# Scores of the second and third layer on halves of the array's rows, the small attention in columns of its own, and another merge of the streams

**Trace summary.** The page is one execution under the profiler, slowest core; times in us unless marked ns, Lnnn a source line. Parts: engine busy times, 40 slices in busy tenths (PEclk is TensorE's granted clock), DMA queues, the critical chain, the costliest instruction groups (busy, mean ns, idle before and its releaser), DMA issues.

```text
span 1427.0 us, 23823 instructions
## 1 busy us (share of the span) xinstructions
PE 1228.4 (86%) x9238; PEld 722.0 (51%) x9238; DVE 901.3 (63%) x1863; ACT 696.2 (49%) x1678; POOL 336.6 (24%) x349
## 2 busy tenths in 40 slices
PE   8958558789866887689999999955899999999999
PEld 4435235666544665346666676732444332333665
DVE  4788434434545667566776777734557887887475
ACT  2464225765633551055655554422466666666621
POOL 1322450000251211641301041053223351211000
PEclk9978768989887776689999999987999999999998
DMA  8100211432110020213433337321032133000000
GB/s 238 31 1 1 67 49 49 128 105 80 36 31 15 18 75 11 88 66 118 124 91 102 107 107 198 123 65 26 18 80 51 45 91 90 3 3 27 2 8 23
DMA packets 71468, 92.41 MB, mean 65 GB/s; under 512 B 9846, under 2 KB 55670, under 8 KB 69766
## 3 DMA queue, kind: packets, MB, share of 16 engines
q1 hardware_dynamic: 67260, 82.50, 20.4%
q0 software_dynamic: 4096, 8.40, 2.0%
HBM read 62.10 MB, written 28.77 MB: 64 GB/s over the span
## 4 chain that ended last, share of the span: by engine, by line
PE 73%; DVE 11%; ACT 6%; another core or an unknown queue 5%; issue 4%; DMA 0%; SPq 0%; POOL 0%; ACTq 0%; DVEq 0%
PE psB L428 36%; PE psA L428 30%; PE psB L432 5%; PE psA L432 2%; ACT pbuf L1795 2%; ACT pbuf L1709 1%; DVE mx L1462 1%; DVE st L1170 1%; DVE pbuf L1183 1%; DVE arena L1090 1%; ACT L1709 1%; DVE arena L1119 0%; DVE st L1173 0%; DVE pbuf L1191 0%
## 5 line engine op out<-in xcount | busy, mean ns | idle before, releaser
L1795 ACT ACTIVATE pbuf<-psA 128x512 f32<-128x512 f32 (+3 forms) x768 | 351.6, 489 | 256.4 <-PE psA L428 204.3
L1462 DVE TENSOR_REDUCE mx<-psA 128x1 f32<-128x512 f32 (+3 forms) x520 | 326.4, 660 | 103.8 <-PE psA L428 76.3
L428 PE MATMUL psA<-arena 64*64 64x128 f32 (+6 forms) x1504 | 166.4, 306 | 33.5 <-issue 20.3
L1709 ACT ACTIVATE pbuf<-psA,st,rq 128x128 f32<-128x128 f32 x256 | 113.5, 459 | 99.7 <-DVE st L1173 89.5
L428 PE MATMUL psB<-pbuf,arena 128*64 128x128 f32 (+4 forms) x1536 | 138.0, 402 | 16.7 <-ACT pbuf L1721 11.7
L428 PEld LDWEIGHTS psA<-arena 64*64 64x64 f32 (+3 forms) x1504 | 91.7, 146 | 100.1 <-issue 38.5
L428 PE MATMUL psA<-arena,w 96*128 96x512 bf16 (+4 forms) x320 | 113.0, 411 | 1.2 <-issue 0.7
L428 PE MATMUL psA<-w_mdiagT,w_identb 128*128 128x128 bf16 x512 | 110.1, 222 | 0.0
L428 PE MATMUL psB<-xf,wA 128*128 128x128 f32 x624 | 92.6, 293 | 0.8 <-DVE xf L1328 0.8
L1851 POOL CAST arena<-tF 16x512 bf16<-16x512 f32 (+2 forms) x24 | 14.5, 605 | 324.3 <-DVE tF L1471 251.9
L428 PEld LDWEIGHTS psB<-xf,wA 128*128 128x128 f32 x624 | 81.4, 203 | 6.9 <-issue 2.0
(11 more groups left out here) (317 smaller groups left out, 2269.1 us busy)
## 6 DMA issues: line engine op xcount, KB each, us to landing
wA<-in_moe SPq DMA_DIRECT2D x39, 576.0 KB
wA<-in_moe SPq DMA_DIRECT2D x39, 256.0 KB, 3.1
slots_x<-wA SPq DMA_DIRECT2D x20, 256.0 KB, 3.7
slots_y<-tH SPq DMA_DIRECT2D x18, 256.0 KB, 3.6
wA<-slots_x SPq DMA_DIRECT2D x15, 256.0 KB, 3.9
arena<-stack1k SPq DMA_DIRECT2D x4, 768.0 KB, 7.6
arena<-stack2k SPq DMA_DIRECT2D x8, 384.0 KB, 7.0
stack1q<-arena SPq DMA_DIRECT2D x4, 384.0 KB, 3.6
```

The source lines that it names most:

```text
L428: return pe.matmul(out, lhsT, rhs, start=start, stop=stop, skip_group_check=True)
L1462: dv.tensor_reduce(m[:, t, h:h + c], maxb(lay, b, n)("mx", lay, b, n)[:, 0:c * k].rearrange("p (c k) -> p c k", c=c), AX.X, ALU.max) \
L1709: a = ac.activation(sm[:, k, :], S[:, P * k:P * k + P], ACT.Exp, bias=st[:, 4 + k:5 + k], scale=rq(b)[:, 4 * h + k, kv, x:x + 1], accum_ou ...
L1795: ac.activation(pb(lay, b, s, j)[:, 0:T - q0_], scoreb("ex", lay, b, s, j)[:, 0:T - q0_], ACT.Exp, bias=0.0, scale=1.0) \
```

**Timings so far.**

- time, median of 3 runs: 1414.93 us (1413.4 to 1420.77)
- profiled execution, its own time: 1428.82 us
- its span in the trace: 1427.0 us
- TensorE matmul busy: 1228.4 us (86%), 9238 matmuls
- TensorE weight load busy: 722.0 us (51%)
- VectorE busy: 901.3 us (63%)
- ScalarE busy: 696.2 us (49%)
- GpSimd busy: 336.6 us (24%)
- share of TensorE in the chain that ended last: 73%
- maxima, VectorE reduction of 128x512 and smaller from psA: 520 of them, 326.4 us
- exponentials, ScalarE from psA: 768 of them, 351.6 us
- mean granted TensorE clock: 0.9

**Computes.**

```python
def _L1_attn_ref(x, ...):          # second layer: causal; two half heads of 4 for each of 16 heads
    q = _apply_rotary(_rms_norm(q), cos, sin) * q_gain
    k = _apply_rotary(_rms_norm(k), cos, sin)
    ...
    mask = jnp.tril(jnp.ones((seqlen, seqlen), dtype=bool))[None, None]
    a1 = _causal_attn(q1, k1, v1, scale, mask)
    a2 = _causal_attn(q2, k2, v2, scale, mask)
    y = jnp.concatenate([a1 - lp * a2, a1 + lp * a2], axis=-1)
    return y @ Wo.T

def _L2_attn_ref(x, ...):          # third layer: 16 heads of 8, no mask
    scores = jnp.einsum('bhqd,bhkd->bhqk', Q, K) / np.sqrt(Hd).astype(jnp.float32)
    attn = jax.nn.softmax(scores, axis=-1)
    ...

x = x + _L0_attn_ref(xn, ...) + _L0_ffn_ref(xn, ...)   # _L0_ffn_ref: a small attention over the
xn = _layernorm(x, axis=-1)                            # 4 blocks, then 8 experts
x = x + _L1_attn_ref(xn, ...) + _L1_ffn_ref(xn, ...)   # experts
xn = _layernorm(x, axis=-1)
x = x + _L2_attn_ref(xn, ...) + _L2_ffn_ref(xn, ...)   # low-rank experts
xn = _layernorm(x, axis=-1)
x = x + _L3_attn_ref(xn, ...) + _L3_ffn_ref(xn, ...)
```

**Modification.**

- The 96 stacked rows of a head become 48, in rows 0 to 47 or 64 to 111 of the array, with the 6 or 3 rows of maxima behind them (48 or 112 on). In the second layer the half is `h // 16`, in the third `h % 2`. Keys of the third layer are no longer padded with zeros to both groups, so GpSimd's clearing of them goes. Rows beyond those named are not used.
- The order of the heads in `mx` and `ex` is set so that neighbouring matmuls alternate between the halves.
- A causal mask of 128 rows becomes two matmuls of 64 rows on the half of its score: of 64 columns each in `mx`, of 64 and 128 columns in `ex`.
- The small attention's q, k and v lie in the columns of the experts' weights `wA` and in other free columns of `av`; the second block's clearing of `kk[1]` moves from `q0` to `k0`, with fewer waits in front of it.
- MERGE is another string of the same twelve streams.

```diff
+        kvq = [wA[:, T * k:T * k + T] for k in range(7)] + [av[:, 8752:9264]]
+        qkv = [[kvq[b], kvq[4 + b], av[:, 16384 + T * b:16896 + T * b]] for b in range(NB)]
-        qkv = av[:, 9728:15872].rearrange("p (b a c) -> p b a c", b=4, a=3)
-        HR = {1: 108, 2: 102}
+        HM = {1: 6, 2: 3}
+        def half_of(lay, h):
+            return h // 16 if lay == 1 else h % 2
+
+        def rows_of(lay, h, with_max):
+            o = 64 * half_of(lay, h)
+            return slice(o, o + 48 + (HM[lay] if with_max else 0))
+
+        def turn(lay, j):
+            return (0, 2, 1, 3)[j] if lay == 1 else j
...
             def mx(lay, b, n):
...
                 for h, t, o in tops_of(lay)[n]:
                     k = (t + 1) * P if CAUSAL[lay] else T
-                    m = mm(bank[:, o:o + k], HQ[lay][i][0:96, h % 8, t * P:(t + 1) * P], HK[lay][i][0:96, kof(lay, h), 0:k],
+                    r = rows_of(lay, h, False)
+                    m = mm(bank[:, o:o + k], HQ[lay][i][r, qof(lay, h), t * P:(t + 1) * P], HK[lay][i][r, kof(lay, h), 0:k],
                            True, not CAUSAL[lay])
                     if CAUSAL[lay]:
-                        m = mm(bank[:, o + k - P:o + k], mdiagT, identb, False, True)
+                        r = rows_of(lay, h, False).start
+                        r = slice(r, r + 64)
+                        for c in range(2):
+                            e = o + k - P + 64 * c
+                            m = mm(bank[:, e:e + 64], W["mdiagc"][r, c, :], W["identc"][r, c, 64 * c:64 * c + 64], False, c == 1)
...
             def ex(lay, b, s, j):
...
-                g, _ = tile_of(lay, n)[j]
+                g, _ = tile_of(lay, n)[turn(lay, j)]
                 q0_, bank, causal = kb * P if CAUSAL[lay] else 0, scoreb(*u), CAUSAL[lay]
-                m = mm(bank[:, 0:T - q0_], HK[lay][i][0:HR[lay], kof(lay, g), kb * P:(kb + 1) * P],
-                       HQ[lay][i][0:HR[lay], g % 8, q0_:T], True, not causal)
+                r = rows_of(lay, g, True)
+                m = mm(bank[:, 0:T - q0_], HK[lay][i][r, kof(lay, g), kb * P:(kb + 1) * P],
+                       HQ[lay][i][r, qof(lay, g), q0_:T], True, not causal)
                 if causal:
-                    m = mm(bank[:, 0:P], identb, mdiagT, False, True)
+                    r = slice(r.start, r.start + 64)
+                    for c in range(2):
+                        w = 64 * c + 64
+                        m = mm(bank[:, 0:w], W["identc"][r, c, :], W["mdiagc"][r, c, 0:w], False, c == 1)
...
             def q0(b, p):
-                if b == 1 and p == 0:
-                    for t in range(4):
-                        dv.wait_ge(*ln_xc.at("h2", t))
-                    dv.wait_ge(*bo_done.at(3))
-                    dv.memset(kk[1][:, :, 0:64], 0.0).then_inc(*zeroed1.up())
...
             def k0(b, kv):
+                if (b, kv) == (1, 0):
+                    dv.wait_ge(*bo_done.at(3))
+                    dv.wait_ge(*bx_mm.at(0))
+                    dv.memset(kk[1][:, :, 0:64], 0.0).then_inc(*zeroed1.up())
...
-            def clr(lay, b):
-                if lay == 2:
-                    po.wait_ge(*(pv_mm.at(1, b + 1, 31) if b else wo_mm.at(3, 1)))
-                    po.memset(HK[2][b].rearrange("p g c -> p (g c)").bitcast(F32), 0.0).then_inc(*kz_done.up(b))
```

More of the change, by code:

```diff
@@ L33 @@
[L33 to L37, removed]
@@ L48 @@
[L48 to L52, removed]
+    "12a2ca3lclc2lclcl5clc2l2clclcl4cl2cl3cl2clclc2l2clb3cb2cjb3cb2jbcjbj2cjcjc2j2c3j2cbc2jcb2cjbj2c2j2cb"
@@ new lines @@
+    "j2cj2cjbcl2jcj5cbjcjcj3cjlj3cljljlblj2lbljlj3l2j2bl2c2jljljc2l2jcljc2j3lc2jb2j2bcjcj3cj2c2l5cbjbj2cj"
+    "2c2jcb2c2jcjc2jcj2bjcj3c3jb4cj2c2lcj3c2jbjc2j4cjc3bcj4cjl3cj2cjcjcbj2c4j3cj2cjcb2jb5cj2c2j3c3lj4lclj"
+    "lcjclclcjclclcjcjc5lblbcbj2cjcjcbc2j3cj2cj2c2bjl2jljl2jbljljbljbljcjlajb2l2jal4jb3jljlbjljl2jbj2lbac"
+    "3jbjajbl4jcl4jl3jc2b2j2d2b2jd2jbjbdjajdjb2jdb5jdb3jb2jc2jajb3jdj3ba3jc3jbejejebja2je3j2e3jej2ejae2j3"
+    "ej2eac2ea2ea2e2c2ecec9ec16ec3ed2ed2ece2dbebebdbe2bek2bebebe2bck2bk2bdbekebcbebebekebcbebk2e2be2bk2bd"
@@ new lines @@
+    "cbebkbebekeb2e2bebebkcdbkebec2beke2bec2bk2b2ebckcdcbcbecbcb2ebcb2kbebdbkcbckebcebebdbeb2cbeke2bekb2e"
+    "3bekbk2e2bcebebdbdbkbebecbke2becb2ek2bek2bc2bdbk2bebekbebeb2ecke2cbebcec2kbdebe2bebceb2e2bk2ed2bcebk"
+    "be2bebkebkbebebcebek2ebkebe2bc2bekbcbc2eckckdbkbebebckbebe2kbebe2cb2ebck2b2ecebcbcebk2bcebk2cec2bekb"
+    "ebebkbcbebcebke2bebk3c2becbebecbebekebecbde2be2kceceb3cbk2b2ceck2b2cebebecbkebcke2becebcbece2bkbe2be"
+    "b2kbe2bcbebcbekbebekb2ebdbkbcebc2bcbkebk2be2bcebkcbeb2cebkbecbebe2ckce2bckbe2cbecebcece2bcdke2beb2eb"
@@ new lines @@
+    "ebke2be2kbcb2ebceb4c2e5cb2ebekcbec3be2kbebcbebekebecbcbkc2bcbdbcbkdb2ebkbebebk2ekeb2c2b2e2ceckb2cecb"
+    "2ck2ekcb2eb3cece2cke2bebebeke2bece2bekbekebebcbc2e2bckdebcebckecb2e2cb2cbekecbdecbcbk2b2ecbckb2ebke2"
+    "becebeckebebebekebe2bebebcbebke2be2cbk2ebckce2cbe3cebck2bebeceb2cebk2bcecbebe2ceck2ece2bekc2e2cekcbe"
+    "cbeb2ck2ceb3ce4bke4bkbebebeb2e2bke2bekbek2bebebebekeb4e2bk3bebeb2ebekebkbk2b2e2be2bkbkbcebe2bek2bcab"
+    "ebek2bcbke2bk2e3be2bebk2bkbcackbkebabe2bkcd2k2bd2bk2bk2bd2bdk2bak2bkb2e2bebekbcbe3bk2babkbe2ba2bkdk2"
@@ new lines @@
+    "bc2bebekbebebk2b2ebke2bkbebebebkbebe2b2k2b2e4bekebedke2becbk2be2b2e2bk2bk2bebebebebkc2b2ekbebkbebe2b"
+    "kbebkb2ebe2bke2bekebekebe2bebebd2b2e2kbebe2be3bek2babebkdkbebekbebe2be3bekbek2b2ke2baebke2bkek2bea2e"
+    "2bkbebaebebekbebekebe2b2k3beb2ebd2bedk2beb2ebk2e2bed2b2ekebebdbebe2kebdebk2eba2bedebebkebebek2ebebkb"
+    "ebebk2ebabebebd2e2bkbebedbebekbebekebebk2ekbebek2e2bkbebekebebebe2b2ebkb2ebekbebekebebc2beke2bekebeb"
+    "e2bebedkbe2b2eke2b2eke2bkb2ebe2b2e2bekbebab2eke2bebk2e2bebebek2b2edekbekb2e2be2b2e2bek2ekebebkebebke"
@@ L55 @@
+    "2bekb2ebke2bekebebe2b2e2becke2beke2bcekbekbeb2e2bebecbekebeae2bece2bkbebk2b2ekebebkebeba2b2eke2beabe"
+    "becke2b2e2bekebe2bebekbebekbebebebkbebekb2ebc2e2bkbebkebek2b2ekb2ceckfe2beckbebebae2bekbeabebcgebkbc"
+    "2be2kebec2bebfg2bgakcf2bkgacg2b2f2bkf2bkc2bf2bkg2bf2bkbgbfg2bk2bk2bfk2bk2bfg2bgf2bk2bga2bg2khckg2hkc"
+    "fkhgahfahafghifh2chc2ic2hcicgcicici2chicich2chcicicih2ch3ci2ci2ci2ci2c")
 class Semaphore:
@@ L241, in build @@
             W[n] = sb("w_" + n, list(d[n].shape))
-        for n in ("identb", "mdiagT", "selR", "lower", "onesb"):
+        for n in ("identb", "identc", "mdiagc", "selR", "lower", "onesb"):
             W[n] = sb("w_" + n, list(d[n].shape), BF16)
         ident, ones = W["ident"], W["ones"][:, :]
-        identb, mdiagT = W["identb"][:, :], W["mdiagT"][:, :]
+        identb = W["identb"][:, :]
         vecs = W["vecs"]
@@ L279, in build @@
         a1 = Ring([w0[:, 2816:3328].rearrange("p (s t c) -> p s t c", s=2, t=4)])
-        HB = {1: [(arena[:, 0:2048], arena[:, 2048:4096]), (w0[:, 0:2048], arena[:, 10240:12288]),
-                  (wide0[:, 0:2048], arena[:, 12288:14336])],
-              2: [(w0[:, 0:2048], arena[:, 14336:18432]), (wide0[:, 0:2048], arena[:, 10240:14336]), (wA[:, 0:2048], arena[:, 0:4096])]}
+        HB = {1: [(arena[:, 0:2048], arena[:, 2048:3072]), (w0[:, 0:2048], arena[:, 10240:11264]),
+                  (wide0[:, 0:2048], arena[:, 12288:13312])],
+              2: [(w0[:, 0:2048], arena[:, 14336:16384]), (wide0[:, 0:2048], arena[:, 10240:12288]), (wA[:, 0:2048], arena[:, 0:2048])]}
         HD = {1: 4, 2: 8}
@@ L292, in build @@
               2: [res[:, 576 * k:576 * k + 576].rearrange("p (t g r) -> p t g r", t=4, g=16) for k in range(NBUF)]}
-        HDR = {lay: {k: [nc.dram_tensor(f"scr{lay}{k}{b}", (3, r, T), BF16, kind="Internal").ap() for b in range(NB)]
-                     for k, r in (("m0", HG[lay] // 2), ("m1", HG[lay] // 2))} for lay in HB}
+        HDR = {lay: {k: [nc.dram_tensor(f"scr{lay}{k}{b}", (2, 3, r, T), BF16, kind="Internal").ap() for b in range(NB)]
+                     for k, r in (("m0", HG[lay] // 4), ("m1", HG[lay] // 4))} for lay in HB}
         STACK = {lay: {k: [nc.dram_tensor(f"stack{lay}{k}{b}", (96 * 8, T), BF16, kind="Internal").ap() for b in range(NB)] for k in "qk"}
@@ L298, in kof, with qof @@
         def kof(lay, h):
-            return h % 8 // 4 * 4 + h // 8 if lay == 1 else h
-        def quad(n):
-            return (0, 2, 1, 3)[n]
+            return h % 8 // 4 * 2 + h // 8 % 2 if lay == 1 else h // 2
+        def qof(lay, h):
+            return h % 8 if lay == 1 else h // 2
+        def half_of(lay, h):
[5 more added lines that the diff above has]
+            return (0, 2, 1, 3)[j] if lay == 1 else j
         def tile_of(lay, n):
@@ L307, in tile_of @@
                 return [(8 * j + 4 * hf + r, 2 * j + hf) for j in range(4)]
-            return [(4 * quad(n) + j, 4 * quad(n) + j) for j in range(4)]
+            return [(4 * n + j, 4 * n + j) for j in range(4)]
         def tops_of(lay):
             if lay == 2:
-                return [((4 * quad(n) + j, t, 0),) for n in range(4) for j in range(4) for t in range(4)]
```

(84 more changed lines are left out.)

26 lines of the change are left out of this document (3 added, 23 removed).

**Estimate beforehand.** TensorE was taken to bound the second and third layer's scores, waits the first layer. Gains of 22 + 8 + 7 = 37 us were to take 1414.9 to 1378 us, range 1345 to 1411.

**Outcome.** New time over old: 1.0503, so slower.

| | before | after |
|---|---|---|
| time, median of 10 runs each | 1415.11 us (1410.36 to 1423.72) | 1488.2 us (1478.15 to 1495.84) |
| ratio | | 1.0503, 95% interval 1.0471 to 1.0535 |
| profiled execution, its own time / span | 1428.82 / 1427.0 us | 1487.64 / 1485.8 us |
| TensorE matmul busy, matmuls | 1228.4 us, 9238 | 1257.5 us, 10262 |
| VectorE / ScalarE busy | 901.3 / 696.2 us | 901.5 / 689.8 us |

What follows compares the result with a forecast made beforehand.

Steps and rivals of the forecast that it cites:

- TensorE bounds the stage and VectorE is next.: Second and third layer scores: TensorE busy 99.74 and 98.70 of 100 us, VectorE at 75.34 and 80.63.
- In the third layer neighbours on different halves run side by side, 50 us less of TensorE, 22 us of the time.: Third layer's 512 unmasked score matmuls: alternating halves overlap, 50 us less TensorE; VectorE and bank hand-overs leave 22 us.
- In the second layer only the mask's last piece hides; 8 us less.: Second layer: only the mask's last piece runs beside the next score, and masks become two matmuls; 8 us off.
- the doubt: Second layer's 1024 more mask matmuls cost 30 us or more, third gains only 15: 1430 us; slower side's chance 0.08.
- The first layer gains 7 us by the new columns and the order.: First layer, living on waits: second block's projections start before the small attention is through; with the merge 7 us.
- The way to the slower side is 1024 masks that don't hide, 1430 us.: Extra second-layer masks cost 30 us or more, VectorE limits the third layer's gain to 15; slower side's chance 0.08.

**Why the prediction was wrong.**

**The main cause.** The prediction priced a score on half of the rows as if it could stand next to any other matmul for nothing. It can't. In this kernel the scores alternate with the experts' matmuls, transposes and norms, all on 128 rows, and each change between up to 64 and 128 rows adds 0.085 to 0.1 us to the distance between the two matmuls. So does a change of the columns in use, and both at once cost as much as one. At the same order of the streams the halves bring 403 such changes of kind more and 109 us more at the lower clock, and the kernel takes 1488.2 us in place of 1436.07 us. The other 21 of the 73 us come with the new order of the streams and the new columns. The medians over all neighbours at full clock in the traces before and after (distance from a matmul's start to that of the next):

| first matmul | next of the same kind | next of another kind |
|---|---|---|
| bf16, 512 columns, before | 0.220 us | |
| bf16, 512 columns, on half of the rows | | 0.316 us (next on all rows) |
| bf16, 64 columns, on half of the rows | 0.032 us | 0.117 us (next on all rows) |
| bf16, 128 columns, on half of the rows | 0.057 us | 0.144 us (next on all rows) |
| float32, 128 columns, on all rows | 0.112 us | 0.207 us (next on half of the rows) |

Three runs show that changes of kind cost this much, whatever the rows of the scores and the number of matmuls. The kernel before with its scores left on 96 to 108 rows and only the causal masks split onto 64 rows took 1702.2 us; with its scores cut to 66 rows, which makes no change of kind beside 128, it took 1426.96 us (both against 1410.73 us). The changed kernel with its masks put back on all rows, 1024 matmuls fewer but 1622 changes more, took 1753.31 us. That is an estimated 0.16 us for each change more in this run, and 0.15 us in the one with split masks (1895 changes more, 291 us), with what the clock does in it.

The Trainium skill, "TensorEngine Tiling (Array Packing)", section "Key Properties", states that changing the tiling mode, as opposed to the tile, drains TensorE. The traces agree, at the 0.085 to 0.1 us above: by that rule each alternation of halves and full matmuls wanted a term of its own in the sum.

**Where it acts.** Counted in the traces: a change is a matmul whose successor has another class of rows (up to 32, up to 64, more) or of columns. The second layer is taken from the first layer's last addition to the last exponential of the second, the third from there to its own last exponential. The stages are those of one profiled execution each; that of the kernel before took 1428.82 us, 14 us above its median, so they show somewhat less than the 73 us (58.8 us from span to span).

| kernel | time, us | second layer: us, changes, us at 1.2 GHz | third layer: the same |
|---|---|---|---|
| before | 1415.11 | 562.5, 275, 89 | 247.4, 151, 0 |
| new MERGE alone | 1438.61 | 578.3, 265, 106 | 254.7, 148, 0 |
| new MERGE and columns, full scores | 1436.07 | 577.4, 265, 106 | 259.4, 148, 12 |
| after (halves, split masks too) | 1488.2 | 614.8, 557, 191 | 263.7, 259, 36 |
| after, old MERGE | 1465.64 | 596.3, 585, 160 | 264.4, 287, 44 |
| after, all on one half | 1633.88 | 657.9, 556, 212 | 388.7, 260, 280 |
| after, masks on all rows | 1753.31 | 899.5, 2178, 567 | 267.7, 260, 44 |
| before, masks on half of the rows | 1702.2 | 856.6, 2170, 389 | 247.4, 151, 0 |
| before, scores on 66 rows | 1426.96 | 568.6, 275, 116 | 259.1, 151, 27 |
| before, scores on 32, 38 or 44 rows | 1965.43 | 966.9, 2207, 751 | 395.4, 508, 262 |

At one and the same order (third and fourth row) the halves add 403 changes; at 0.09 us that is an estimated 36 us. They also add 109 us at the lower clock, which cost up to half of that, 55 us. Against these 91 us at most stand the measured 52 us (42 us of these two layers in the profiles), so running side by side gave back an estimated 40 to 50 us at most.

The clock is thus the larger term of the loss, and two things are seen to lower it. Changes do: with scores on 96 to 108 rows and the masks alone on 64, the second layer spent 389 of 856.6 us at 1.2 GHz, where the kernel before spent 89 of 562.5 us. Half-row scores with nothing beside them do too: with all scores on one half and the same 260 changes in the third layer, it spent 280 of 388.7 us there, where the changed kernel spent 36 of 263.7 us. How the 109 us divide between the two wasn't separated. Some 42 of them lie between 1000 and 1100 us (granted clock 0.76, and 0.97 with full scores at the same order), just behind a stretch at the border of the two layers in which TensorE has little to do in both kernels (5.20 busy of 20 us, and 4.48 with full scores).

**Point by point.**

- "TensorE bounds the stage and VectorE is next." Right for the kernel before. But relief of TensorE never came: over the third layer VectorE did the same 187.7 and 187.5 us of work, in 247.3 us before and in 263.7 us after.
- "In the third layer neighbours on different halves run side by side, 50 us less of TensorE, 22 us of the time." The mechanism is there, but weaker: in the third layer the mean distance between two neighbouring scores of 512 columns at full clock fell from 0.250 us to 0.202 us, which on 332 such neighbours is 16 us, not 50. Only 94 of the 313 of them at full clock start within 0.01 us of each other. The changes of kind on both sides of each short run of scores, and the clock, took it back: the layer went from 259.4 to 263.7 us at the same order.
- "In the second layer only the mask's last piece hides; 8 us less." Wrong in sign: 577.4 to 614.8 us at the same order, with 292 changes more. The direction of the doubt was right for a wrong reason, for the extra mask matmuls are not the cost. With the masks put back on all rows, 1024 matmuls fewer, the kernel took 1753.31 us: the split of the masks onto the half of their score is what avoids two changes for each score.
- "The first layer gains 7 us by the new columns and the order." No gain can be told from noise. It ends 4.6 us earlier (545.7 to 541.1 us), but three kernels that leave the first layer as it was, and change only scores or masks of the kernel before, end it at 532.6 to 535.1 us, and the order alone at 536.8 us. The order also has a price that the prediction didn't have: the new MERGE alone makes the kernel before 1.0221 (1.018 to 1.0263) times as long, in the second layer (562.5 to 578.3 us) and in the third (247.4 to 254.7 us). Why the order is worse there was not followed further; with the columns it is 21 of the 73 us.
- "The way to the slower side is 1024 masks that don't hide, 1430 us." The side was right, its cause and size weren't; that side had been given a chance of 0.08.

The failed step is thus the sum's silent zero: no term for what a matmul on half of the rows costs the full matmuls beside it, an estimated 36 us in 403 changes, and none for the clock, 109 us more at 1.2 GHz. Besides, the order of the streams was counted as a gain and cost 21 us, and the overlap of the third layer was put at 50 us where 16 us can be seen.

**What stays open.** The clock. Why changes of kind lower it isn't shown; the busy time doesn't tell of it, as the masks on half of the rows took it to 0.77 in a window with TensorE recorded as busy for 100.00 of 100 us. Rows matter as well: with nearly as many changes in the second layer (2178 and 2170), scores on half of the rows between full masks spent 567 us at 1.2 GHz, and full scores between half masks 389 us. Whether scores on 48 to 54 rows would lower the clock with no change of kind at all was not measured. The halves also brought another order of heads and other transfers for the stacking, and no run has these without the halves; recorded idle time of TensorE in the two layers grew from 75 to 96 us at the same order. Nor was an order tried in which scores stand in longer runs, so that fewer changes are paid for the same overlap.

**What to carry to other kernels.**

Before splitting the array for one family of matmuls, count how often that family alternates with matmuls of another shape of tile: each change costs about 0.1 us, in which an estimated 200 and more bfloat16 columns pass (512 of them take 0.22 us), so a run of scores between two changes has to save more than both. Accumulations onto a split matmul must be put on the same split, or each of them pays twice. And read the cost of a matmul from the distance to its successor of another kind too: its duration doesn't show a change of kind (0.39 us for a score with and without one behind it), and the busy share shows neither that nor the lower clock. (The lower clock does show in the duration: medians of 0.38 and 0.63 us for a score of 512 columns.)

**What the runs showed of the hardware.**

- A change between matmuls on 48 to 64 and on 128 rows costs 0.085 to 0.1 us at full clock in either direction (0.220 to 0.316 us behind 512 columns). Matmuls on 66, 96, 102 and 108 rows behave as those on 128: no added distance between them (medians of 0.219 to 0.226 us behind 512 columns).
- The same price was in the kernel before, unnoticed, between scores and the value matmuls that use 5 or 9 columns of the array each: 0.309 us behind 512 columns, 0.149 us behind 128, in place of 0.220 and 0.059 us.
- Two matmuls on different halves can start 0.003 to 0.004 us apart, and each lasts as long as one alone (0.39 us, two scores of 512 columns of the third layer). The Trainium skill, "TensorE: Matmul & The Clock Gate", section "Why this matters for your kernels", gives starts at most 4 ns apart for matmuls on distinct row groups; the traces agree.
- The granted clock can fall to 1.2 GHz with TensorE recorded as busy throughout: 100.00 of 100 us at a mean of 0.56 with scores on 32 and 44 rows between full masks, 98.91 at 0.54 with all scores on one half.
- Taking side-by-side execution away from the changed kernel costs 146 us (1488.2 to 1633.88 us). From the one profiled execution to the other (1487.64 to 1657.04 us) the time at the lower clock grows by 276 us, which can account for up to 138 of the 169 us between them: here matmuls side by side save time and hold the clock up.
